# Routing the experts in two passes instead of four, with the second dispatch held back, in a decoder on one core

### What does this kernel compute?

```python
def _L0_ffn_ref(da_input_thoughts, Wr, br, W1, b1, W2, b2, W3, b3):
    x = da_input_thoughts
    n_experts = Wr.shape[1]
    logits = jnp.einsum('bsd,de->bse', x, Wr) + br
    probs = jax.nn.softmax(logits, axis=-1)
    top_w, top_i = jax.lax.top_k(probs, K)
    top_w = top_w / jnp.sum(top_w, axis=-1, keepdims=True)
    cw = jnp.sum(jax.nn.one_hot(top_i, n_experts, dtype=x.dtype) * top_w[..., None], axis=2)
    out = jnp.zeros_like(x)
    for e in range(n_experts):
        h = jnp.einsum('bsd,dh->bsh', x, W1[e]) + b1[e]
        h = jnp.einsum('bsh,hk->bsk', h, W2[e]) + b2[e]
        a = jax.nn.silu(h)
        y = jnp.einsum('bsh,hd->bsd', a, W3[e]) + b3[e]
        out = out + cw[..., e:e + 1] * y
    return out
```

### What does the change do?

The routing is done in two passes, one for wave 0 and one for waves 1 to 3 together: `choose` and `number` run on 16 tiles and then on 48, with one scan for each wave inside the second pass. VectorE normalises its half of all tiles ahead of both passes. TensorE forms the logits of all waves first; four of the eight merges come before the places of the second pass and four after. GpSimd waits for step 7 of the preparation before dispatch 1. Scores and counts lie in other parts of PSUM, and some SBUF scratch is shared. The transfers, their buffers in DRAM and the blocks are as before.

```diff
@@ -1004,21 +1004,26 @@
         lean = m.sb("lean", [PARTS, TILES])
         xn = m.sb("xn", [PARTS, WAVES, WTILES, D])
         xt = m.sb("xt", [PARTS, WCHUNKS, CTOK])
-        per_wave = [PARTS, WTILES, EXPERTS]
-        lg, eq, pick, rest, hot, slot = (m.sb(n, per_wave) for n in (
+        ROUTES = ((0, 1), (1, WAVES))
+        most = max(end - w for w, end in ROUTES)
+        routed = [PARTS, most * WTILES, EXPERTS]
+        lg, eq, pick, rest, hot, slot = (m.sb(n, routed) for n in (
             "lg", "eq", "pick", "rest", "hot", "slot"))
-        hots = m.sb("hots", [PARTS, 2] + per_wave[1:])
-        picked = m.sb("picked", [PARTS, 2] + per_wave[1:])
-        best, best2, first = (m.sb(n, [PARTS, WTILES]) for n in ("best", "best2", "first"))
+        hots = m.sb("hots", [PARTS, 2] + routed[1:])
+        picked = (lg, rest)
+        best, best2, first = (m.sb(n, [PARTS, most * WTILES]) for n in ("best", "best2", "first"))
         gap = m.sb("gap", [PARTS, WAVES, WTILES])
-        tot, run, place = (m.sb(n, [PARTS, EXPERTS, WTILES]) for n in ("tot", "run", "place"))
-        blk, whole, upto, base = (m.sb(n, [PARTS, EXPERTS]) for n in ("blk", "whole", "upto", "base"))
-        index_f = m.sb("index_f", [PARTS, 2, WTILES])
+        tot, run = (a[:].rearrange("p t e -> p (t e)").rearrange("p (k t) -> p k t", t=WTILES)
+                    for a in (eq, pick))
+        place = m.sb("place", [PARTS, most * EXPERTS, WTILES])
...
@@ -1047,7 +1052,9 @@
         s_ld = [m.sem(f"group_in{n}") for n in range(RING)]
         ident = g.const[:, C_ID:C_ID + 128]
         turned = (p_x[:, 0, :], p_x[:, 1, :], p_h[:, 0, :], p_t[:])
-        counted = (p_l[:], p_h[:, 1, :])
+        scored = (p_h[:, 1, 0:128], p_l[:, 0:most * 128])
+        below = (p_h[:, 1, 128:256], p_x[:, 0, 0:most * 128])
+        counted = (p_h[:, 1, 256:384], p_x[:, 1, 0:most * 128])
         groups = BLOCKS // GROUP
         total = WAVES * BLOCKS
         with nc.Block() as block:
...
@@ -1099,6 +1106,7 @@
                                 xn[:, w, t, :], None).then_inc(s_out[w], 16)
 
                 dispatch(0)
+                pool.wait_ge(s_prep, 7)
                 dispatch(1)
                 dispatch(2)
                 dispatch(3)
@@ -1122,19 +1130,19 @@
 
                 def logits(w, c):
                     pe.wait_ge(s_xt, w * WCHUNKS + c + 1)
-                    need(pe, s_index, w - 1)
+                    r = 0 if w == 0 else 1
                     for u in range(PER_CHUNK):
-                        t = c * PER_CHUNK + u
-                        last = mm(counted[w % 2][:, t * EXPERTS:(t + 1) * EXPERTS],
+                        t = (w - ROUTES[r][0]) * WTILES + c * PER_CHUNK + u
+                        last = mm(scored[r][:, t * EXPERTS:(t + 1) * EXPERTS],
                                   xt[:, c, u * D:(u + 1) * D], wr[:], start=True, stop=True)
                     last.then_inc(s_lg, 1)
 
-                def places(w):
-                    pe.wait_ge(s_hot, w + 1)
-                    flat = hot[:].rearrange("p t e -> p (t e)")
-                    mm(counted[w % 2][:, 128:256], g.const[:, C_LESS:C_LESS + 128], flat,
-                       start=True, stop=True)
-                    mm(counted[w % 2][:, 256:384], g.const[:, C_ONES:C_ONES + 128], flat,
+                def places(r):
+                    pe.wait_ge(s_hot, r + 1)
+                    tiles = (ROUTES[r][1] - ROUTES[r][0]) * WTILES
+                    flat = hot[:, 0:tiles, :].rearrange("p t e -> p (t e)")
+                    mm(below[r], g.const[:, C_LESS:C_LESS + 128], flat, start=True, stop=True)
+                    mm(counted[r], g.const[:, C_ONES:C_ONES + 128], flat,
                        start=True, stop=True).then_inc(s_pre, 1)
 
                 def merge(e):
@@ -1188,16 +1196,15 @@
                         turn(w, c)
                     if w == 0:
                         pe.wait_ge(g.s_router, 16 * 2)
-                    if w > 0:
-                        places(w - 1)
+                    if w == 1:
+                        places(0)
                     for c in range(WCHUNKS):
                         logits(w, c)
-                    if w > 0:
-                        merge(2 * w - 2)
-                        merge(2 * w - 1)
-                places(WAVES - 1)
-                merge(EXPERTS - 2)
-                merge(EXPERTS - 1)
+                for e in range(EXPERTS // 2):
+                    merge(e)
+                places(1)
+                for e in range(EXPERTS // 2, EXPERTS):
+                    merge(e)
                 pe.wait_ge(s_mkept, 2 * EXPERTS)
                 for e in range(EXPERTS):
                     for hb in range(2):
...
@@ -1320,58 +1321,85 @@
...
+                def choose(r):
+                    w, end = ROUTES[r]
+                    n = (end - w) * WTILES
+                    by_expert = lambda a: bc(a.rearrange("p (o e) -> p o e", o=1), PARTS, n, EXPERTS)
+                    wide = lambda a: bc(a.rearrange("p (t o) -> p t o", o=1), PARTS, n, EXPERTS)
                     order = by_expert(g.const[:, C_EIGHT:C_EIGHT + 8])
-                    dve.wait_ge(s_lg, WCHUNKS * (w + 1))
-                    then(v.tensor_tensor(lg[:], counted[w % 2][:, 0:WTILES * EXPERTS].rearrange(
-                        "p (t e) -> p t e", e=EXPERTS), by_expert(br[:]), ALU.add))
+                    dve.wait_ge(s_lg, WCHUNKS * end)
...
+                def number(r):
+                    w, end = ROUTES[r]
+                    waves = end - w
+                    n, k, b = waves * WTILES, waves * EXPERTS, waves * BLOCKS
+                    turned_ = lambda a: a.rearrange("p (w t e) -> p w e t", w=waves, e=EXPERTS)
+                    by_wave = lambda a: a.rearrange("p (w e) t -> p w e t", w=waves)
                     flat = lambda a: a.rearrange("p e t -> p (e t)")
-                    dve.wait_ge(s_pre, w + 1)
-                    then(v.tensor_scalar(tot[:], counted[w % 2][:, 256:384].rearrange("p (t e) -> p e t", e=EXPERTS),
-                                         float(4 * D), None, ALU.mult))
-                    then(v.tensor_tensor_scan(flat(run[:]), g.const[:, C_SCAN:C_SCAN + 128], flat(tot[:]),
-                                              0.0, ALU.mult, ALU.add))
-                    then(v.tensor_scalar(blk[:].rearrange("p (e o) -> p e o", o=1),
-                                         run[:, :, WTILES - 1:WTILES], (PARTS - 1) / 2, 1.0 / PARTS,
-                                         ALU.add, ALU.mult))
-                    then(v.tensor_scalar(whole[:], blk[:], MAGIC, None, ALU.add))
-                    then(v.tensor_scalar(blk[:], whole[:], -MAGIC, None, ALU.add))
-                    then(v.tensor_tensor_scan(upto[:], g.const[:, C_SCAN + 1:C_SCAN + 1 + EXPERTS], blk[:],
-                                              0.0, ALU.mult, ALU.add))
-                    v.tensor_tensor(base[:], upto[:], blk[:], ALU.subtract)
...
-                normed(0)
                 for w in range(WAVES):
-                    if w + 1 < WAVES:
-                        normed(w + 1)
-                    if w == 0:
-                        dve.wait_ge(g.s_router, 16 * 2)
-                    choose(w)
-                    number(w)
+                    normed(w)
+                dve.wait_ge(g.s_router, 16 * 2)
+                for r in range(len(ROUTES)):
+                    choose(r)
+                    number(r)
```

More of the change, by code:

```diff
@@ L1006, in experts_block @@
         xt = m.sb("xt", [PARTS, WCHUNKS, CTOK])
-        per_wave = [PARTS, WTILES, EXPERTS]
-        lg, eq, pick, rest, hot, slot = (m.sb(n, per_wave) for n in (
+        ROUTES = ((0, 1), (1, WAVES))
+        most = max(end - w for w, end in ROUTES)
+        routed = [PARTS, most * WTILES, EXPERTS]
+        lg, eq, pick, rest, hot, slot = (m.sb(n, routed) for n in (
             "lg", "eq", "pick", "rest", "hot", "slot"))
-        hots = m.sb("hots", [PARTS, 2] + per_wave[1:])
-        picked = m.sb("picked", [PARTS, 2] + per_wave[1:])
-        best, best2, first = (m.sb(n, [PARTS, WTILES]) for n in ("best", "best2", "first"))
+        hots = m.sb("hots", [PARTS, 2] + routed[1:])
+        picked = (lg, rest)
+        best, best2, first = (m.sb(n, [PARTS, most * WTILES]) for n in ("best", "best2", "first"))
         gap = m.sb("gap", [PARTS, WAVES, WTILES])
-        tot, run, place = (m.sb(n, [PARTS, EXPERTS, WTILES]) for n in ("tot", "run", "place"))
-        blk, whole, upto, base = (m.sb(n, [PARTS, EXPERTS]) for n in ("blk", "whole", "upto", "base"))
-        index_f = m.sb("index_f", [PARTS, 2, WTILES])
+        tot, run = (a[:].rearrange("p t e -> p (t e)").rearrange("p (k t) -> p k t", t=WTILES)
+                    for a in (eq, pick))
+        place = m.sb("place", [PARTS, most * EXPERTS, WTILES])
+        blk, whole, upto, base = (m.sb(n, [PARTS, most * EXPERTS]) for n in (
+            "blk", "whole", "upto", "base"))
+        index_f = m.sb("index_f", [PARTS, 2, most * WTILES])
```

(102 more changed lines are left out.)

### What does the profiler show before the change?

How to read it: one execution, slowest core, us unless ns; L and a number is a source line. 1 busy time by engine, 2 the same in 40 slices (tenths; PEclk the granted TensorE clock), 3 DMA queues, 4 the chain that set the end, 5 groups by cost and what they waited for, 6 DMA issues and landing times. The chain is left out here.

```text
span 1665.1 us, 45750 instructions
## 1 busy us (share of the span) xinstructions
PE 1480.1 (89%) x16504; PEld 1152.1 (69%) x16505; DVE 1084.8 (65%) x2898; ACT 1035.0 (62%) x2057; POOL 551.4 (33%) x569
## 2 busy tenths in 40 slices
PE   3899959999669998999999689999979899997998
PEld 2688847777447776778988556766644688885776
DVE  6333348888777777654457589987835566666863
ACT  3532368999458886437777566677535566663584
POOL 0000023333215554377777665411100344431000
PEclk9999989999859999579999789999989899998999
DMA  7599987777231111325556211000012221112011
GB/s 244 136 241 240 238 217 224 212 193 217 62 122 31 29 27 28 150 72 165 162 163 165 80 34 29 23 1 1 1 31 78 71 60 59 59 59 76 6 38 64
DMA packets 181224, 170.95 MB, mean 103 GB/s; under 512 B 22128, under 2 KB 167024, under 8 KB 177904
## 3 DMA queue, kind: packets, MB, share of 16 engines
q1 hardware_dynamic: 172912, 152.56, 32.6%
q0 software_dynamic: 8192, 16.79, 3.3%
HBM read 88.02 MB, written 67.11 MB: 93 GB/s over the span
## 5 line engine op out<-in xcount | busy, mean ns | idle before, releaser
L674 POOL TENSOR_TENSOR core_spread<-core_top,g_delta 128x512 bf16<-128x512 bf16 x192 | 200.3, 1043 | 368.3 <-DVE core_top L732 312.4
L719 DVE TRANSPOSE_TENSOR_REDUCE core_top<-core_p_s 128x32 bf16<-128x1024 f32 x192 | 240.0, 1250 | 113.6 <-PE core_p_s L857 110.8
L766 ACT ACTIVATE core_prob<-core_p_s 128x1024 f32<-128x1024 f32 x192 | 196.7, 1025 | 106.6 <-PE core_p_s L825 102.0
L857 PEld LDWEIGHTS core_p_s<-core_qm,core_kst 64*128 64x128 f32 x3072 | 190.1, 190 | 80.5 <-issue 70.1
L857 PE MATMUL core_p_s<-core_qm,core_kst 64*128 64x128 f32 x3072 | 226.7, 288 | 11.3 <-ACT core_qm L793 8.4
L875 PE MATMUL core_p_o<-core_vb,core_prob 128*64 128x36 f32 x6144 | 216.7, 227 | 9.5 <-DVE core_on L752 8.9
L875 PEld LDWEIGHTS core_p_o<-core_vb,core_prob 128*64 128x64 f32 x6144 | 195.4, 138 | 35.6 <-issue 12.4
L783 ACT ACTIVATE core_kst<-attn_kt,g_const 128x256 f32 (+1 forms) x384 | 162.9, 498 | 14.9 <-PEq L447 12.1
L1097 POOL DMA_INDIRECT rows_to_experts<-moe_xn,experts_index x128 | 124.7, 974 | 65.9 <-issue 38.7
L918 POOL DMA_INDIRECT experts_yg<-rows_of_experts,experts_index x128 | 125.2, 978 | 38.5 <-issue 37.6
L489 PEld LDWEIGHTS bias_p_b<-place_qi,bias_rel 128*64 128x64 f32 x2048 | 113.1, 138 | 16.9 <-issue 7.6
(11 more groups left out here) (263 smaller groups left out, 2817.1 us busy)
## 6 DMA issues: line engine op xcount, KB each, us to landing
bias_scratch<-bias_keep SPq DMA_DIRECT2D x64, 512.0 KB, 6.7
core_bt<-bias_scratch SPq DMA_DIRECT2D x64, 512.0 KB, 5.1
core_vb<-attn_v SPq DMA_DIRECT2D x384, 36.0 KB, 1.9
moe_xb<-rows_to_experts SPq DMA_DIRECT2D x80, 128.0 KB
rows_of_experts<-experts_yb SPq DMA_DIRECT2D x80, 128.0 KB, 1.9
core_mt<-in_mask SPq DMA_DIRECT2D x64, 128.0 KB
rows_to_experts<-g_zero SPq DMA_DIRECT2D x3, 2560.0 KB, 19.3
g_x<-in_x SPq DMA_DIRECT2D x8, 512.0 KB, 7.9
```

What stands on the lines that cost most here:

```text
L674: nc.gpsimd.tensor_tensor(spread[:, par, :, :], bc(top2[:, par, :].rearrange("p (n o) -> p n o", o=1), PARTS, 16, 32), bc(g.delta[:].rearr ...
L719: v.tensor_reduce(top[:, par, :], p_s[:, slot, :, :].rearrange("p g (n c) -> p (g n) c", c=32), AX.X, ALU.max, apply_transpose=True).then_ ...
L766: nc.scalar.activation(prob[:, par, :, :, :, :, :].rearrange("p g b h r i -> p (g b h r i)"), p_s[:, ph % SLOTS, :, :].rearrange("p g c -> ...
L857: last = mm(p_s[:, slot, half, at:at + 2 * SEQ], kst[rows, gs, 2 * sub + b, jh, :], qm[rows, gs, 2 * sub + b, :], start=not mask and at == ...
```

### What were the times without the change?

| what | value |
|---|---|
| time, median of 3 | 1671.06 us (1664.61 to 1672.31) |
| profiled execution, its own time | 1666.88 us |
| span of the profiled execution | 1665.1 us |
| TensorE busy | 1480.1 us (89%) |
| TensorE weight loads busy | 1152.1 us (69%) |
| VectorE busy | 1084.8 us (65%) |
| ScalarE busy | 1035.0 us (62%) |
| GpSimd busy | 551.4 us (33%) |
| dispatches, line 1097 | 128 of 974 ns |
| gathers, line 918 | 128 of 978 ns |

### What was predicted before the run?

GpSimd's chain was taken to end the experts' stage; its second dispatch, waiting until about 738, plus 202 us gives 940, 7.6 us later. 1671.06 + 7.6 = about 1678.5; predicted 1678 us, range 1670 to 1686.

### Faster or slower?

Run time stayed within half a per cent, up by 0.47%.

The changed kernel took 1676.32 us, median of 16 executions (1667.78 to 1685.57), against 1670.01 us of the kernel before, also of 16 (1664.61 to 1672.66). By the medians it is 6.3 us slower. The ratio is 1.0047 with a 95% interval of 1.0031 to 1.0063. It is not the quotient of the medians, which is 1.0038; the means of the same executions, 1677.51 and 1669.63 us, lie 7.9 us apart and give 1.0047.

What follows compares the result with a forecast made beforehand.

Steps and rivals of the forecast that it cites:

- What set the end of the stage: Experts' stage: GpSimd's chain of dispatches and gathers, not TensorE's, ends it, by some 3 us.
- the two chains: Experts' stage: TensorE with its helpers (routing, merging, preparation, 160 blocks), beside GpSimd issuing 128 dispatches, then 64 gathers.
- The constant distance: GpSimd, second dispatch to last gather: 202.0 us of unbroken issue, before and after the change.
- A gain in front that is lost: Start of TensorE's blocks: up to 2 us earlier, lost because blocks wait for gathers in the last seven rounds.
- The size: Whole kernel: 7.6 us later, 1671.06 us becoming about 1678.5.
- the end of the preparation: Before the blocks: estimated at about 738 us, between 734 and 741; the second dispatch waits for it.
- The rival: Routing: TensorE keeps its upper clock, preparation ends at 733, GpSimd 2.6 us late, time 1673; within 0.5% had chance 0.47.

Runs made afterwards that it cites:

- all eight traces: Traced executions of the kernel before, it with the wait, the changed kernel three times, and it with wait taken out, longer wait or merges between; spans 1665.1 to 1692.7 us.
- the third trace of the changed kernel: The changed kernel run once more, unaltered, for another profile; it took 1678.76 us, span 1676.9 us.

### Why was the prediction right?

**What set the end of the stage.** The prediction said that GpSimd's unbroken row of dispatches and gathers ends the experts' stage, and not TensorE. That was right, and it is the main cause of the outcome: the one new line, GpSimd waiting for step 7 of the preparation (of the memory layer's weights) ahead of dispatch 1 (the second wave's 32 transfers), pushed that row back. With this line alone added to the kernel before, the time rose to 1677.83 us (ratio 1.0042, interval 1.0025 to 1.0058), against 1676.32 us for the whole change (1.0047, 1.0031 to 1.0063). With it alone taken out of the changed kernel, the time came back to 1668.32 us (0.9992, 0.9981 to 1.0003). With a wait for the eighth block, later still, in its place it rose to 1687.57 us (1.0095, 1.0068 to 1.0123).

The prediction put the margin between the two chains at some 3 us. The wait that shows it is shorter: VectorE, with its part of the last blocks done, waited 1.95 us for the last gathers. With the wait taken out, where the blocks started 3.3 us later than in the kernel before, 0.84 us was left. So GpSimd's row ends the stage, but the blocks are close behind it.

**The constant distance.** The prediction's sum took 202.0 us from the start of dispatch 1 to the last gather of the second wave. It was 201.4 to 202.2 us in all eight traces, with starts between 730.7 and 756.2. The Trainium skill, in "DMA: Bandwidth & Descriptors", section "SWDGE vs HWDGE vs iDMA", says that for transfers issued from GpSimd a core of that engine computes the descriptors in software. The trace agrees in so far as a dispatch occupies GpSimd for 0.96 us and the next starts some 1.26 us after it (0.96 + 0.30 issue).

**A gain in front that is lost.** The prediction expected the blocks to start up to 2 us earlier and to lose this before late gathers. The loss was there: between the blocks VectorE waited seven times for gathers, 11.3 us in all, against 1.9 us before, and TensorE's busy time between 860 and 880 us fell from 18.50 to 14.15. The gain was not: in three traces of the changed kernel the preparation's last awaited step began at 743.0, 741.4 and 740.2, against 739.3 before. The start of the blocks did not decide the end, within the few microseconds that these traces cover: with the wait taken out, that step began at 742.6, the first block at 743.0 against 739.7 before, and the span was 1666.6 us against 1665.1. With the merges put back between the logits, the first block began at 739.0 and the last gather still at 940.59, 201.4 us behind dispatch 1.

**The size.** The prediction gave 7.6 us (1678 us from a base of 1671.06). The medians differ by 6.3 us (1676.32 and 1670.01), the means by 7.9. The term that was mis-sized is the end of the preparation: it was put at about 738, between 734 and 741, and the traces have dispatch 1 at 740.8, 742.0 and 743.6, that is 10.1 to 12.9 us behind the 730.7 of the traced kernel before instead of 7.6. The total still came out near the prediction, and in this there is luck. The sum took its rows from an execution 3.1 us under the median of the kernel before, and the traces of the changed kernel are of executions 1.0, 2.4 and 5.2 us above theirs. So the traced shift is larger than that of the medians. Where an execution of median time of the kernel before spends its 3.1 us was not traced.

**Why the preparation was not earlier.** The estimate of about 738 counted on TensorE being nearly always busy; it had no term for the clock. In the changed kernel TensorE was busy for 10.00 of 10 us from 692 to 702 and from 702 to 712, at a granted clock of 0.50 in both, which is the lower of its two levels, 1.2 of 2.4 GHz; before, it had been 0.84 and 0.72 in these windows. The logits of waves 2 and 3 now follow each other without merges between them. With the merges put back between the logits the granted clock was 0.84 in both windows and the step began at 738.6.

The other traces bear this out once step 7 is timed from the start of the first dispatch, which itself lay between 687.3 and 691.7 us. In the four traces with 0.50 in both windows (two of the changed kernel, the one with the wait taken out, the one with the longer wait) it started 54.06 or 54.07 us after the first dispatch. In the third trace of the changed kernel, the same program with 0.53 and 0.66, it came after 50.8 us. In the three with 0.84 or more in the first window and 0.72 or more in the second (the kernel before with and without the wait, and the merges put back) it came after 49.3 to 49.9 us. So the low clock goes with 4.2 to 4.8 us of the delay, and the rest of the spread comes from when the first dispatch starts.

The Trainium skill, in "TensorE: Matmul & The Clock Gate", section "Part 1: The HAM clock gate", names the same two levels and ties the lower one to an engine that has been idle. The levels agree; the tie to idleness does not fit these windows, in which the engine is marked busy throughout, and the measurement decides. That the order of the merges matters for the time over many executions is not shown: with the merges put back the ratio was 1.0048 (1.0030 to 1.0067), the same as without.

**The rival.** The prediction's strongest way to no loss was that TensorE stays at its upper clock, the preparation ends at 733 and the time is 1673 us. None of the traces of kernels with the wait shows dispatch 1 before 739.2. The fastest of the 16 executions of the changed kernel, 1667.78 us with a span of 1666.0, may be such a case: in the eight traces the end lies 933.6 to 936.5 us behind the start of dispatch 1, which by estimate puts that start at 730 to 732. It was not traced.

### What carries over to other kernels?

Before an instruction of an engine is put behind another engine's work, look whether that engine issues without a gap from there to the end of the stage. If it does, and if it is the chain that ends last, a wait ahead of it moves the end by as much as it moves the chain: here the last gather followed the start of dispatch 1 by 201.4 to 202.2 us, wherever that start lay. Engines that wait for its results are held back with it: TensorE's first block began only 3.7 us late, and its last product 13.0. A busy share does not show such a chain, for GpSimd was busy for only 15.12 of 20 us, the rest being issue. The cheap test is to add the wait alone to the kernel as it stands: here one line reproduced the whole loss.

### What was not expected of the hardware?

TensorE can stand at its lower clock while its row in the profile is full: 0.50 with 10.00 us busy in each of two windows of 10 us, filled mostly with matmuls of only 8 columns behind weight loads of 128x128 (the ends of matmuls are modelled by the profile). With the two merges put between such rows it was granted 0.84, likewise with 10.00 us busy.

The changed kernel was also less steady: it spread over 17.8 us in 16 executions, the kernel before over 8.1 in 16. Neither half of the change did this alone in the executions on record. With the wait taken out the spread was 3.9 us in 12, though in its trace the preparation was as late; the kernel before with the wait spread over 6.1 us in 8. The kernels that have both the two passes and the wait spread widely too, over 15.8 us in 6 with the longer wait and over 14.6 in 11 with the merges put back. It would fit that the two passes make the end of the preparation vary and the wait hands this on to the row of transfers that sets the end: the three traces of the changed kernel have dispatch 1 within 2.8 us (740.8 to 743.6). Over 18 executions the time falls as the mean granted clock rises, from 1685.57 us at 0.932 to 1667.78 us at 0.944. But TensorE's clock also falls while it is held up by late gathers (0.96 between 860 and 880 us and, with the wait alone in the kernel before, 0.83; 1.00 in the kernel before), so this does not say which comes first; it was not taken apart.
